# A spectral convolution in one long kernel: forward transform with two pairs of early banks, filters stacked from ScalarE's queue, matrix turns moved to its end, and 14 of 16 blocks formed in pairs

**Profile.** One profiled execution on the slowest core, in us unless ns is written; L12 is line 12 of the kernel. 1 busy time (PEld: TensorE's weight loads), 2 busy tenths in 40 slices (PEclk: granted clock), 3 DMA queues, 4 the chain that ended last, 5 costly groups with the idle time before them and its releaser, 6 DMA issues.

```text
span 3716.7 us, 165832 instructions
## 1 busy us (share of the span) xinstructions
PE 3284.6 (88%) x68813; PEld 1797.1 (48%) x68813; DVE 1516.6 (41%) x3464; ACT 1568.5 (42%) x5664; POOL 622.7 (17%) x754
## 2 busy tenths in 40 slices
PE   5999999987799999978777888888888888888888
PEld 3455555534588888868323333333333333333333
DVE  4766676685677777759884000000000000000000
ACT  3566575632466666632214333333333333333333
POOL 1011010125644444433010000000000000000000
PEclk8999999998799999989888999999999999999999
DMA  5000000035222222244000000000000000000000
GB/s 98 6 9 13 20 2 19 8 117 164 75 41 41 41 41 41 41 112 130 0 0 2 4 4 4 4 4 4 4 4 4 4 4 4 4 4 4 4 4 5
DMA packets 191635, 101.59 MB, mean 27 GB/s; under 512 B 127793, under 2 KB 179445, under 8 KB 189119
## 3 DMA queue, kind: packets, MB, share of 16 engines
q1 hardware_dynamic: 188584, 85.96, 9.8%
q0 software_dynamic: 2896, 13.64, 1.0%
HBM read 56.67 MB, written 42.14 MB: 27 GB/s over the span
## 4 chain that ended last, share of the span: by engine, by line
PE 29%; ACT 15%; issue 6%; DVE 3%; DVEq 0%; ACTq 0%; POOL 0%; POOLq 0%
PE bank L875 24%; ACT WORK L1081 14%; PE bank L580 1%; PE bank L859 1%; PE bank L867 1%; PE bank L595 1%; DVE N L1148 1%; PE bank L852 0%; DVE sums L1406 0%; PE bank L586 0%; DVE sums L1405 0%; DVE X L1422 0%; PE bank L822 0%; ACT A L1070 0%; DVE N L1159 0%
## 5 line engine op out<-in xcount | busy, mean ns | idle before, releaser
L884 PE MATMUL bank<-spread_w 128*32 128x512 f16 x11656 | 1157.4, 377 | 0.0
L875 PEld LDWEIGHTS bank<-WORK,WT 128*32 128x32 f32 x25088 | 494.7, 108 | 1120.7 <-ACT WORK L1081 1117.7
L1081 ACT ACTIVATE WORK<-bank 128x4 f32<-128x4 f32 x3136 | 542.9, 173 | 1156.3 <-PE bank L875 1156.3
L875 PE MATMUL bank<-WORK,WT 128*32 128x4 f32 x25088 | 770.0, 183 | 184.7 <-ACT WORK L1081 9.4
L1452 DVE COPY WORK<-bank 112x128 f32<-112x128 f32 x112 | 32.7, 292 | 1622.6 <-PE bank L867 1622.6
L1352 DVE COPY G<-bank 128x512 f32<-128x512 f32 x784 | 496.0, 685 | 162.5 <-PE bank L767 98.5
L1029 ACT COPY G<-bank 128x512 f32<-128x512 f32 x784 | 418.8, 594 | 229.6 <-PE bank L767 148.4
L789 PE MATMUL bank<-G,E 128*32 128x128 f32 x12544 | 406.7, 276 | 3.2 <-issue 3.2
L538 POOL TENSOR_TENSOR WORK<-X,WORK 128x112 f32<-128x112 f32 x112 | 53.3, 476 | 1758.5 <-ACT WORK L1081 1758.5
L884 PEld LDWEIGHTS bank<-spread_w 128*32 128x32 f16 x11656 | 347.6, 99 | 0.0
L789 PEld LDWEIGHTS bank<-G,E 128*32 128x32 f32 x12544 | 327.9, 110 | 24.3 <-issue 4.4
(11 more groups left out here) (209 smaller groups left out, 3533.1 us busy)
## 6 DMA issues: line engine op xcount, KB each, us to landing
u_freq_d<-u_f POOLq DMA_DIRECT2D x16, 784.0 KB, 4.6
u_in<-u_freq_d SPq DMA_DIRECT2D x49, 256.0 KB, 2.9
y_freq_d<-y_out SPq DMA_DIRECT2D x196, 64.0 KB, 1.6
y_in<-y_freq_d SPq DMA_DIRECT2D x16, 784.0 KB
out_dram<-WORK SPq DMA_DIRECT2D x448, 14.0 KB
A<-in_x_dram SPq DMA_DIRECT2D x4, 1568.0 KB, 21.4
x_parked_d<-X SPq DMA_DIRECT2D x4, 1568.0 KB, 5.9
X<-x_parked_d SPq DMA_DIRECT2D x4, 1568.0 KB, 10.3
```

Source lines behind the costliest of these rows:

```text
L875: mm = pe.matmul(bank[s][o:o + C // 4, B * t:B * t + B], WT[:, WV_R, o:o + C // 4], prev, start=False, stop=True, skip_group_check=True)
L884: pe.matmul(bank[6][o:o + C // 4, :], filler[:, o:o + C // 4], filler[:, 0:512], start=True, stop=True, skip_group_check=True)
L1081: act.activation(ys[:, s, B * t:B * t + B], bank[s][:, B * t:B * t + B], ACT.Sigmoid).then_inc(y_ready, 1)
```

**Starting point.**

| what | value |
|---|---|
| median of three runs | 3717.17 us |
| profiled execution's own time / its span | 3718.61 us / 3716.7 us |
| mean granted clock of TensorE over the span | 0.967 |
| busy over the span: TensorE, ScalarE, VectorE, GpSimd | 3284.6, 1568.5, 1516.6, 622.7 us |
| forward stage, first to last `halve` | 814.9 to 960 us |
| `halve`, each of five operations / `unfold` of one transform | 0.56 us / 4.3 us, and 1.2 us more with its store |
| loop, 982.5 to 1628 us: busy TensorE, VectorE, ScalarE, GpSimd | 641.17, 485.95, 427.13, 296.17 of 645.5 us |
| granted clock in 920 to 940, 940 to 960, 960 to 980 and in the loop | 0.50, 1.00, 0.51, 0.99 |

**Computes.**

```python
def _stu_conv(phi, u, n):                 # phi: (L, K), u: (b, sl, d)
    sgn = jnp.where(jnp.arange(sl) % 2 == 0, 1.0, -1.0)
    Vf = jnp.fft.rfft(phi, n=n, axis=0)
    Uf_p = jnp.fft.rfft(u, n=n, axis=1)
    Uf_m = jnp.fft.rfft(u * sgn3, n=n, axis=1)
    U_plus = irfft(Vf * Uf_p)[:, :sl]
    U_minus = irfft(Vf * Uf_m)[:, :sl] * sgn
...
out = einsum('btkd,k,kde->bte', U_plus, sigma ** 0.25, Mpp)
out = out + einsum('btkd,k,kde->bte', U_minus, sigma ** 0.25, Mpm)
out = out + sum_i(shift(u, i) @ M_u[i])
...
t = t + L0_ffn(_ln_t(t))                  # layer 0; layer 1 follows: conv, then a scan over 3136 tokens
```

**Patch.** Forward stage: `turn_tokens` uses banks 4 and 5 alone (it waits for the copies of the transform before), and the early pair of products alternates between banks 6, 7 and 0, 1, so that it waits for the `halve` before the last one. The filters are stacked by DMAs that ScalarE issues after transforms n = 8 to 11 (in four parts, 25 DMAs in all), not by SyncE. The matrix turns move to n = 14 and 15: VectorE does five (were six) and ScalarE three (were two). GpSimd cuts the filters for the first two chunks ahead of the last `unfold`, and stores that transform in two parts, so that the first two chunks are loaded before the second part is stored. Loop: blocks 12 and 13 are formed in pairs too; TensorE waits for ScalarE's copies once per group (for the group before it) and not at each block; ScalarE copies the product behind block 13.

```diff
@@ -60,13 +60,15 @@
 CHUNKS = TAUS // CHUNK
 ROWS = 3 * (K + 2)
 PART = CHUNK * 2
+EARLY = (6, 0)
 SHIFTS = 2 * LPH - 1
 E_BLOCK = 8
 E_BLOCKS = C // E_BLOCK
-HALVES = 12
+HALVES = 14
 GROUPS = [(0, 1, 2), (3, 4, 5), (6, 7, 8), (9, 10, 11), (12, 13), (14, 15)]
-LANE = [k % 3 if k < HALVES else k % 2 for k in range(E_BLOCKS)]
+LANE = [k % 3 if k < 12 else k % 2 for k in range(E_BLOCKS)]
 USED_BEFORE = [k - 3 if 3 <= k < 14 else k - 2 if k >= 14 else (k - 2, k - 2, k - 5)[k] for k in range(E_BLOCKS)]
+USED_AHEAD = {0: -2, 1: -1, **{group[0]: group[0] - 1 for group in GROUPS[1:]}}
 SPLIT_TOP = 4096.0
 
 
...
@@ -330,22 +332,6 @@
                     sp.dma_start(m_rows[row:row + K + 2].rearrange("k d e -> k (d e)"), m_d.ap()[par, h]).then_inc(m_stacked, 16)
             sp.dma_start(m_rows[ROWS:64].rearrange("k d e -> k (d e)"), m_d.ap()[0, 0, 0:64 - ROWS]).then_inc(m_stacked, 16)
 
-            sp.wait_ge(v_split, 1)
-            for par in range(2):
-                for j, h in enumerate((0, 1, 0)):
-                    row = 64 * par + (K + 2) * j
-                    for l2 in range(2):
-                        l = 2 * l2 + par
-                        sp.dma_start(V_st[row:row + K, l2].rearrange("k f r -> k (f r)"),
-                                     v16[K * l:K * l + K, h].rearrange("k f r -> k (f r)")).then_inc(v_stacked, 16)
-                    for r, first in ((K, 2), (K + 1, 1 - par)):
-                        sp.dma_start(V_st[row + r:row + r + 1].rearrange("k l f r -> k (l f r)"),
-                                     ar_v[32 * h:32 * h + 1, first:first + 2].rearrange("k l f r -> k (l f r)")
-                                     ).then_inc(v_stacked, 16)
-
-            sp.dma_start(V_st[ROWS:64].rearrange("k l f r -> k (l f r)"),
-                         ar_v[2:2 + 64 - ROWS, 0:2].rearrange("k l f r -> k (l f r)")).then_inc(v_stacked, 16)
-
             def load_chunk(c, s):
                 sp.dma_start(u_in[s][:, :, :, :].rearrange("p n f r -> p n (f r)"),
                              u_d.ap().rearrange("s b d f -> d (s b) f")[:, :, ds(c * PART, PART)]).then_inc(u_loaded[s], 16)
@@ -359,10 +345,12 @@
                     sp.dma_start(y_d.ap()[:, ds(c * CHUNK + 4 * j, 4), :],
                                  y_out[s][32 * j:32 * j + 32, :].rearrange("p (f e) -> p f e", f=4)).then_inc(y_stored[s], 16)
 
-            for s in range(2):
-                sp.wait_ge(u_stored[s], 8 * LPH * B)
+            sp.wait_ge(u_stored[0], 8 * LPH * B)
+            sp.wait_ge(u_stored[1], 8 * LPH * B - 16)
+            sp.wait_ge(u_first, 16)
             load_chunk(0, 0)
             load_chunk(1, 1)
+            sp.wait_ge(u_stored[1], 8 * LPH * B)
             with sp.Fori(0, CHUNKS // 2 - 1) as i:
                 for s in range(2):
                     sp.wait_ge(u_used, 2 * i + s + 1)
@@ -457,7 +445,12 @@
                 pool.wait_ge(halved, r + 1)
                 a, b, c, d, minus_b = [halves[r % 2][0:rows, i] for i in range(5)]
                 quarter = [out[:, QUART * i:QUART * (i + 1)] for i in range(4)]
-                pool.tensor_tensor(quarter[0].rearrange("p j r -> p r j"), a, c, ALU.add)
+                first = pool.tensor_tensor(quarter[0].rearrange("p j r -> p r j"), a, c, ALU.add)
+                if r == LPH * B:
+                    first.then_inc(u_quarter, 1)
+                    pool.wait_ge(u_quarter, 1)
+                    pool.dma_start(u_d.ap()[LPH - 1, B - 1][:, 0:2 * QUART],
+                                   quarter[0].rearrange("p j r -> p (j r)")).then_inc(u_first, 16)
                 pool.tensor_tensor(quarter[1][:, :, 0], b[:, 0], d[:, 1], ALU.add)
                 pool.tensor_tensor(quarter[1][:, :, 1], b[:, 1], d[:, 0], ALU.subtract)
                 pool.tensor_tensor(quarter[2][:, :, 0], a[:, 0], c[:, 0], ALU.subtract)
@@ -466,13 +459,6 @@
                 pool.tensor_tensor(quarter[3][:, :, 1], minus_b[:, 1], d[:, 0], ALU.subtract).then_inc(u_made, 1)
                 pool.wait_ge(u_made, r + 1)
 
-            unfold(0, LPH * K, v_f[:, :, :])
-            for n in range(LPH * B):
-                if n >= 2:
-                    pool.wait_ge(u_stored[n % 2], 16 * (n // 2))
-                unfold(n + 1, C, u_f[:, n % 2])
-                pool.dma_start(u_d.ap()[n // B, n % B], u_f[:, n % 2].rearrange("p f r -> p (f r)")).then_inc(u_stored[n % 2], 16)
-
             def cut_filters(c, s):
 
                 if not (isinstance(c, int) and c < 2):
@@ -481,6 +467,20 @@
                 pool.tensor_tensor(V_c[s][0:64 + ROWS], cols.unsqueeze(1).broadcast_to([64 + ROWS, 2, 2, PART]),
                                    parity[0:64 + ROWS, :].unsqueeze(2).unsqueeze(3).broadcast_to([64 + ROWS, 2, 2, PART]), ALU.mult
                                    ).then_inc(v_cut_out, 1)
+
+            unfold(0, LPH * K, v_f[:, :, :])
+            for n in range(LPH * B):
+                if n >= 2:
+                    pool.wait_ge(u_stored[n % 2], 16 * (n // 2))
+                if n == LPH * B - 1:
+                    pool.wait_ge(v_stacked, 16 * 25)
+                    pool.wait_ge(m_split, 1)
+                    for s in range(2):
+                        cut_filters(s, s)
+                unfold(n + 1, C, u_f[:, n % 2])
+                at = 2 * QUART if n == LPH * B - 1 else 0
+                pool.dma_start(u_d.ap()[n // B, n % B][:, at:],
+                               u_f[:, n % 2].rearrange("p f r -> p (f r)")[:, at:]).then_inc(u_stored[n % 2], 16)
 
             def windows(c, s):
 
@@ -503,9 +503,8 @@
                 pool.tensor_tensor(e[1][:, :, :, 1], e[0][:, :, :, 0], unit[:, :].unsqueeze(2).broadcast_to([C, CHUNK, SHIFTS * B]), ALU.mult
                                    ).then_inc(u_used, 1)
 
-            pool.wait_ge(v_stacked, 16 * 25)
+            pool.wait_ge(u_stored[1], 8 * LPH * B)
             for s in range(2):
-                cut_filters(s, s)
                 windows(s, s)
             with pool.Fori(1, CHUNKS // 2) as i:
                 for s in range(2):
@@ -726,9 +725,9 @@
             def turn_tokens(n):
 
                 for h in range(2):
-                    if n >= 2:
-                        pe.wait_ge(xt_kept, 2 * n - 3 + h)
-                    o = bank[4 + 2 * (n % 2) + h]
+                    if n >= 1:
+                        pe.wait_ge(xt_kept, 2 * n - 1 + h)
+                    o = bank[4 + h]
                     for x in range(4):
                         mm = pe.transpose(o[0:FR, x * C:(x + 1) * C], tokens[:, n % B, n // B, 2 * h + x // 2, x % 2, :], ident[:, :])
                     mm.then_inc(xt_turned, 1)
@@ -738,11 +737,12 @@
                 for h in (1, 0):
                     if r and h:
                         pe.wait_ge(p1_kept, r)
-                    if r and not h:
-                        pe.wait_ge(halved, r)
+                    if r >= 2 and not h:
+                        pe.wait_ge(halved, r - 1)
                     for p in (2 * h, 2 * h + 1):
+                        o = bank[p if h else EARLY[r % 2] + p]
                         for c in range(FC):
-                            mm = pe.matmul(bank[p][0:rows, 0:2 * QUART], left(p, c), table[:, p, c].rearrange("i r f -> i (r f)"),
+                            mm = pe.matmul(o[0:rows, 0:2 * QUART], left(p, c), table[:, p, c].rearrange("i r f -> i (r f)"),
                                            start=(c == 0), stop=(c == FC - 1))
                     mm.then_inc(p1_mm if h else p0_mm, 1)
 
@@ -758,7 +758,8 @@
             def form(c, s, k):
 
                 if not (isinstance(c, int) and USED_BEFORE[k] < 0):
-                    pe.wait_ge(g_kept_a, E_BLOCKS * c + USED_BEFORE[k] + 1)
+                    if k in USED_AHEAD:
+                        pe.wait_ge(g_kept_a, E_BLOCKS * c + USED_AHEAD[k] + 1)
                     pe.wait_ge(g_kept_v, E_BLOCKS * c + USED_BEFORE[k] + 1)
                 for x in range(E_BLOCK):
                     if k < HALVES:
@@ -792,11 +793,15 @@
                 if k == E_BLOCKS - 1:
                     mm.then_inc(applied, 1)
 
-            pe.wait_ge(m_turned_a, 2)
-            pe.wait_ge(m_turned_v, 6)
+            pe.wait_ge(m_turned_a, 3)
+            pe.wait_ge(m_turned_v, 5)
             pe.wait_ge(v_cut_out, 1)
+            pe.wait_ge(halved, LPH * B)
+            pe.wait_ge(p1_kept, LPH * B + 1)
+            pe.wait_ge(xt_kept, 2 * LPH * B)
             for k in range(E_BLOCKS):
                 form(0, 0, k)
+            pe.wait_ge(u_made, LPH * B + 1)
             with nc.Fori(0, CHUNKS // 2, engines=[mybir.EngineType.PE], hint_back_edge=True,
                          head_slot={mybir.EngineType.PE: 0}) as i:
                 for s in range(2):
@@ -994,7 +999,7 @@
                     act.wait_ge(xt_turned, 2 * n + h + 1)
                     if n >= 2:
                         act.wait_ge(p0_mm, n)
```

(37 more changed lines are left out.)

**Outcome.** Faster: a run takes 0.85% less time than it did.

The changed kernel takes 3687.18 us (median of four runs, 3678.89 to 3690.86) where the kernel before took 3716.28 us beside it: a ratio of 0.9915, 95% interval 0.9896 to 0.9935. It is 29 us faster, 5 us above the predicted 3682 us and inside the range. Its profiled execution took 3687.03 us, with a span of 3685.2 us and a mean granted clock of 0.969.

A forecast was written before the change was run, and what follows sets the result against it. TensorE was taken to bound the loop, and a ring of engines with GpSimd held by stores the forward stage. 3717 - 13 (forward) - 20 (loop) = 3684 us, leaned to 3682 for slack; range 3665 to 3697.

The forecast's parts named there:

- The loop's term: Loop: TensorE is the bound; pairing two blocks saves 0.44 us a chunk, 21 us in 49 chunks; taken as 20 us.
- a little for fewer waits: Loop: fewer waits of TensorE give a little back; no size of its own was stated.
- the loss to ScalarE: Loop: ScalarE's two copies end about 1.5 us after a group starts, against 1.6 us; 0.1 us may be lost.
- The forward stage's term: Forward stage: later matrix turns, spread stacking, earlier filter cutting and a split last store gain about 13 us.
- The 19.4 us for which TensorE stood still: Forward stage: TensorE's 19.43 us stall should go, but not all is gained, since a store held GpSimd 14.55 us.
- splitting the last transform's store and cutting the filters early: Between first blocks and loop: these two edits take another 3 us out of 14 us.
- fit beside: End of forward stage: VectorE's five and ScalarE's three matrix turns fit beside GpSimd's remaining work; no cost counted.
- its last seven transforms: Forward stage: seven unfolds at 5.7 us with stores, plus one 4 us wait; GpSimd ends near 958.5, not 968.
- slack: Earlier half of forward stage gets slack too; for this the forecast leaned from 3684 to 3682 us.
- This ring: Forward stage: engines work in a ring that stood still once, VectorE waiting 22.24 us, then TensorE 19.43 us.
- The way to end slower: Loop: ScalarE's stricter waits lose 0.5 us at six groups in 49 chunks, giving 3831 us; slower overall had chance 0.03.

**Why the forecast held, and which term was mis-sized.**

**The main cause is the loop.** TensorE is busy there nearly throughout, and each steady chunk of the 49 became 0.52 us shorter (13.207 to 12.687 us); first to last product took 627.4 us where it had taken 649.4. The first two chunks and the last do not share the gain: the last chunk's products took 13.6 us where they had taken 12.0. With the loop's edits alone the kernel took 3688.3 us beside 3714.5 (ratio 0.9931, 0.9915 to 0.9948), nearly the whole of the change's 0.9915. With the forward stage's edits alone it took 3709.3 us (0.9991, 0.998 to 1.0002, which holds no change).

**The loop's term, 20 us forecast, 22 us measured.** It was built from 0.44 us a chunk for forming blocks 12 and 13 as pairs (two matmuls of 54 rows side by side in place of one of 118), less 0.1 us that ScalarE's copies might cost, plus a little for fewer waits. Undoing the pairing alone lengthened the period by 0.37 us. The steps of it stand in the timeline: two blocks in pairs take 0.57 us where two of 118 rows take 1.00, and the next group then starts 1.07 us after the products, not 1.01, because it waits for ScalarE: its second copy ends at 1103.57 and TensorE goes on at 1103.70. 0.43 - 0.06 = 0.37. So the loss to ScalarE was read rightly from the copies' durations, as a small one. The other 0.15 us came from waiting for ScalarE once per group, together with copying the product behind block 13 and not behind block 1: of the four groups of three blocks in a chunk three took 0.95, 0.91 and 0.91 us before, and all four take 0.87 to 0.88 now. The forecast had called this "a little"; it is 0.15 of the 0.52 us a chunk. The two edits were not parted from each other. The Trainium skill, TensorEngine Tiling (Array Packing), section "PSUM Bottleneck", warns that once tiling has made TensorE faster (it speaks of a fourfold speedup), the copies out of PSUM may become the bottleneck. The trace agrees in small: it is the 0.06 us at the one group whose forming became shorter than two copies.

**The forward stage's term, 13 us forecast, about 6.5 us measured: this step failed.** From VectorE's first `halve` to TensorE's first product, the kernels with the old stage took 169.0 and 171.6 us, four with the new stage and VectorE's turns as in the change 162.4 to 165.4 us. Most of this scatter lies ahead of the end of GpSimd's second hold; from there the first product took 60.1 and 59.5 us with the old stage and 52.7 to 53.5 with the new one, so the gain itself stands clear. Two parts of the reasoning were right. The 19.4 us for which TensorE stood still could not be won back whole: GpSimd, which takes VectorE's halves and gives their buffers back, was held by its own stores (14.6 and 3.9 us before, 17.5 and 5.0 us after) and had a backlog, and lacked input for only 4.8 and 1.4 us. These 6.2 us are gone. And splitting the last transform's store and cutting the filters early, with which 3 us were to be won, brought the first product 12.1 us behind GpSimd's last operation, for 16.6 before.

What failed is GpSimd's own time, with the claim that the matrix turns at the end would "fit beside" its work. From the end of the long hold its last seven transforms were to take 43.9 us, 5.7 us each and 4 us for one more hold, and so to end 9.5 us earlier. They took 51.0 us, where they had taken 52.6, and ended 150.3 us after the first `halve` for 152.4 before, 2 us earlier. While VectorE copied, four GpSimd operations took 2.31, 2.23, 2.24 and 2.23 us and one before them 2.38, in place of 0.59: 8.4 us in all, a term that the sum did not have. The filters cut ahead of the last transform, its store in two parts and a longer hold are 2.8 us more; a transform with its store alone takes 5.3 us and not 5.7, which gives some back. Moving the turns did not create this cost: in the kernel before, the copies had already lengthened two operations (2.57 us each for 1.00) and the issue of three stores (2.18, 1.62 and 1.56 us for 0.57), 6.8 us in all. So the 6.2 us won were met by 1.6 us more of the copies' blocking and by the 2.8 us. With the same turns made by a reduction, GpSimd's small operations took at most 0.62 us, which shows that VectorE's copies do it and nothing else in that stretch.

How much of the missing 6.5 us is due to the copies is not shown: the reduction takes 3.62 us for the copy's 2.28 and kept TensorE's first blocks back instead. An estimate from the trace after: TensorE waited 2.9 us for GpSimd before its first product, and its first blocks started 1.9 us after the last turn, so 4.8 us, and some 1.4 us more if the last four turns took 1.92 us each. The first blocks themselves now take longer. They are formed at half clock in both kernels (granted clock 0.50, after 14.8 us of idle TensorE; 11.2 before), and the stricter waits for ScalarE stop TensorE for 0.7 to 0.8 us at each group there: the 16 blocks take 12.7 us (13.0 with the pairing undone), and 10.6 to 10.7 with both waits at each block. In the changed kernel this is hidden, since TensorE then waits for GpSimd.

The Trainium skill states the mechanism (SBUF — State Buffer, section "Who interferes with whom"): VectorE and GpSimd share a pair of SBUF ports, a VectorE copy in a two-port mode takes it for the whole instruction, and the other engine is blocked and not merely slowed. The same section says that a reduction never contends. The traces agree with both: one GpSimd operation of 2.2 us to each copy, none of the small ones over 0.62 us beside the reductions. That these copies ran in a two-port mode is inferred from this; the trace does not name the mode.

**The early banks, for whose "slack" the prediction leaned from 3684 to 3682 us, gave nothing.** With them alone undone the first product came after 162.8 us, for 162.4 with them. This ring was held by GpSimd, and another buffer between TensorE and VectorE did not help it. Spreading the issue of the matrices' loads over 20 us did not shorten the holds either (17.8 and 5.7 us). In all eight traces the second hold ends 1.4 to 2.5 us after the last packet of these loads, which points at the loads themselves; no run tests it.

**The way to end slower did not occur.** It had the stricter waits for ScalarE cost 0.5 us at each of six groups in every chunk. In the steady loop they cost 0.06 us at one group of the six. Whether the product's copy behind block 1 would have made them dearer was not run.

**The remainder.** 3.2 us of the 31.5 us between the two spans lie before the forward stage, in code that both share; over the eight traces that point lies between 804.8 and 814.9 us. Such a drift is larger than the whole gain of the forward stage, and is why that gain is read from point to point within each trace.

**Luck in the total.** The total came out 5 us from the forecast, while the forward term missed by about 6.5 us. In the two traces 2 us more from the loop and the 3.2 us of the unchanged start made up for most of that; the agreement of the sum does not speak for its parts.

**What to carry to other kernels.**

In a loop that one engine fills, price the shape of each group of its instructions and the waits between them, per pass: 0.37 us from a shape and 0.15 us from waits and the place of one copy, in each steady chunk of 49, made most of the gain. A long stall that a profile names is worth only what the engine that bounds the ring leaves of it: of 19 us of TensorE's waiting GpSimd went without input for 6.2. And before work of VectorE is moved beside work of GpSimd that bounds the stage, look in the trace for what GpSimd's operations take when a VectorE copy from SBUF to SBUF runs beside them: here the trace of the kernel before had it, 2.57 us for 1.00.

**What the runs showed of the hardware.**

- VectorE's copies of 118x2048 16-bit elements within SBUF and GpSimd's operations lengthen each other when several copies follow each other: GpSimd's went from 0.59 to 2.2 us, and the copy from 1.92 us (median of the kernel before) to 2.28. The issue of a GpSimd store was lengthened too, from 0.57 to as much as 2.18 us.
- The same movement as a reduction over an axis of length one left GpSimd alone but took 3.62 us.
- Waiting for ScalarE at every block and not once per group, together with the product's copy behind block 1, cost TensorE 0.04 to 0.08 us in three of the four groups of 48 short matmuls (0.91 to 0.95 for 0.87 us). At half clock, while the first 16 blocks are formed, the wait once per group costs more: 13.0 us for 10.7 with the pairing undone in both.
